# Perceiver block, pair loop: the keys' first remainder moved behind the context's low remainder in VectorE's order

## The chip, the cores and the metric

The kernel runs on one core of one Trainium2 chip. The metric is the device time of one execution in microseconds; the figure quoted for a kernel is the median of its runs.

## The reference, cut to what matters

Three layers follow each other, each added to x: cross attention to a context, self attention within 32 tokens, and a small mixture of experts. The change lies in the first.

```python
# x: (64, 32, 256); ctx_768: (64, 257, 192); 16 heads of 16
q = (layernorm(x) @ Wq + bq)                 # heads: (64, 16, 32, 16)
k = (ctx_768 @ Wk + bk)                      # heads: (64, 16, 257, 16)
v = (ctx_768 @ Wv + bv)
attn = softmax(clip(q @ k.T * 16**-0.5, -1e4, 1e4))
x = x + (attn @ v) @ Wo + bo
x = x + self_attention(layernorm(x))
x = x + experts(layernorm(x))
```

## The kernel before, in words

All matrix products that need it are made from two parts of each operand: a high part, rounded to the matmul format, and a low remainder (value minus high part). A product is then three passes: high by high, high by low, low by high (PASSES).

The cross attention runs in a **pair loop** (`over_pairs`, L622): 32 steps p = 0 to 31, two batches a = 2p and a + 1 in each, with i = p // 2 and j = p % 2. No planner orders it; the order of each engine is written out by hand in a `step(i, j, p)` per engine, and semaphores join the engines. In step p the engines attend with the two batches of pair p, project keys and values of pair p + 1, and transpose the context of pair p + 2:

- **The context of pair p + 2.** TensorE transposes channels 0 to 127 (`transpose_low`, L192) and channels 128 to 191 (`transpose_high`, L203) into the same PSUM bank psT, one after the other. ScalarE copies the high part out (`context_hi`, L164: part 0 is 128x512, part 1 128x256), then VectorE takes the remainder (`context_lo`, L176). Since the bank is shared, `transpose_high` waits until `context_lo` part 0 has read it: `pe.wait_ge(t_lo, n * 2 + 1)`.
- **The keys of pair p + 1.** TensorE writes psK[0] and psK[1] (`keys`, L218 and L223), ScalarE makes the high parts of both (`keys_hi`, L170), VectorE the remainders `keys_lo(..., 0)` and `keys_lo(..., 1)` (L180), 128x512 each.
- **The scores of batch b.** Half c of `scores` (L863) is six matmuls into the two banks psS; VectorE clips both banks to SC and takes the row maximum (`clip`, L769, two instructions with an accumulator read behind each). There is one set of psS banks, so scores wait for the clips of the half before: `reach(pe, clipped, (b * 2 + c) * 2)`. ScalarE takes the exponentials (L729), TensorE transposes them (L876), ScalarE and VectorE copy one bank each (`weights`, L736 and L775), and L886 multiplies with the values.
- **Once per two pairs**, VectorE finishes a group of four batches: `finish_first` (L788, L790) at the end of a step with j = 0, `finish_odd` (L798, L801) in the following step j = 1 behind the first clip, and `finish_scale` (L808, L810) in the step j = 0 after that.

TensorE's order in one step, from where the change bears on it: values L233 (swapped rows), `transpose_high` first half, scores of a + 1 half 1, `transpose_high` second half, values L242 and L233; then in the next step scores half 0, keys L218 and L223, transposes L876, scores half 1, and so on. The keys also wait for `context_lo` part 1 (`t_lo, n * 2 + 2`).

Of the kernel before, what the change touches and what calls it, by code (L numbers as in the profile page):

```python
# [38 lines left out]
def perceiver_kernel(nc, x, ctx, xwq, xbq, xwk, xbk, xwv, xbv, xwo, xbo, awq, abq, awk, abk, awv, abv,  # L39
                     awo, abo, w_in, w_out, w1, w2, w_gate, gate_bias, out):  # L40
    stack = ExitStack()
    with stack:
# [42 lines left out]
        with cross:  # L85
# [37 lines left out]
            NP = B // 2  # L123
# [17 lines left out]
            def reach(eng, s, value):  # L141

                if not isinstance(value, int) or value > 0:
                    eng.wait_ge(s, value)
# [28 lines left out]
            def context_lo(dve, n, k, part):  # L173
                cols, ps = CHANNELS[part]
                dve.wait_ge(t_hi, n * 2 + part + 1)
                nc.vector.tensor_tensor(TR[k][:, 1, cols], ps, TR[k][:, 0, cols].bitcast(f32), ALU.subtract).then_inc(t_lo, 1)  # L176

            def keys_lo(dve, n, k, c):
                dve.wait_ge(k_hi, n * 2 + c + 1)
                nc.vector.scalar_tensor_tensor(KR[k][:, c, 1, :, 0:LAST], psK[c].rearrange("p (x n) -> p x n", x=2), bk[:, c:c + 1],  # L180
                                               KR[k][:, c, 0, :, 0:LAST].bitcast(f32), ALU.add, ALU.subtract).then_inc(k_lo, 1)
# [80 lines left out]
            with pro:  # L262
# [44 lines left out]
                with nc.Block() as block:  # L307

                    @block.sync
                    def _(sp):  # L310
                        def load_x(b):
                            sp.dma_start(X[:, 4 * b:4 * b + 4, :], x_v[:, 4 * b:4 * b + 4, :]).then_inc(x_in[b], 16)

                        def load_kv(k, w):
                            sp.dma_start(kvraw[:, k, 0, :], w[0:P, :]).then_inc(kv_in[k], 16)
                            sp.dma_start(kvraw[0:64, k, 1, :], w[P:C, :]).then_inc(kv_in[k], 16)
                            sp.dma_start(kvraw[64:P, k, 1, :], w[P:C, :]).then_inc(kv_in[k], 16)

                        load_x(0)
                        sp.dma_start(wqraw[:], xwq.rearrange("(c p) n -> p c n", p=P)).then_inc(wq_in, 16)  # L320
                        load_context(sp, 0, 0)
                        load_kv(0, xwk)
                        load_x(1)
                        sp.dma_start(ctxl[:], ctx[:, LAST, :]).then_inc(cl_in, 16)
                        load_x(2)
                        load_kv(1, xwv)
                        load_context(sp, 1, 1)
                        load_x(3)
                        load_raw(sp)
# [292 lines left out]
            def over_pairs(eng, step):  # L622

                for j in range(2):
                    step(0, j, j)
                for p in range(2, NP - 2):
                    step(p // 2, p % 2, p)
                for j in range(2):
                    step(NG - 1, j, (NG - 1) * 2 + j)

            def before(p, n):
                return not isinstance(p, int) or p < n

            def after(p, n):
                return not isinstance(p, int) or p > n

            with nc.Block() as block:
# [123 lines left out]
                @block.vector  # L761
                def _(dve):
                    def clip(b, k, c):

                        dve.wait_ge(s_done, b * 2 + c + 1)
                        reach(dve, exp_done, (b - 1) * 4)
                        for r in range(2):
                            g = 2 * c + r
                            nc.vector.tensor_scalar(SC[k][:, g, :], psS[r][:, 0:S], -CLAMP, CLAMP, ALU.max, ALU.min,  # L769
                                                    accum_out=neg_max[k][:, g:g + 1]).then_inc(clipped, 1)  # L770

                    def weights(b, k):
                        reach(dve, pv_done, b - 1)
                        dve.wait_ge(pt_done, b + 1)
                        nc.vector.tensor_copy(PTs[k][:, 1, :], psP[1]).then_inc(pt_dve, 1)  # L775

                    def reciprocals(n, k, i):

                        dve.wait_ge(exp_done, n * 8 + 8)
                        if k == 0:  # L780
                            reach(dve, rst_ready, i)
                        nc.vector.reciprocal(recip[:, :, 2 * k:2 * k + 2], sums[k][:]).then_inc(recip_done, 1)

                    def finish_first(i):

                        vl = VLT[:, :, bass.ds(i * G, G)].unsqueeze(3).broadcast_to([P, DC, G, T])
                        dve.wait_ge(pst_ready, i + 1)
                        nc.vector.transpose(PLT[:].rearrange("p n q -> p (n q)"), PST[:].rearrange("p n r d -> p (n r d)")).then_inc(turned, 1)  # L788
                        dve.wait_ge(turned, i * 2 + 1)
                        nc.vector.tensor_tensor(parts[0][:].rearrange("p (c b) q -> p c b q", c=DC),  # L790
                                                PLT[:].rearrange("p (c b) q -> p c b q", c=DC), vl, ALU.mult).then_inc(fin_step, 1)

                    def finish_odd(i):

                        o = psO.rearrange("p (cb e q) -> p cb e q", e=2, q=T)
                        dve.wait_ge(fin_step, i * 3 + 1)
                        dve.wait_ge(pv_done, i * 4 + 4)
                        nc.vector.scalar_tensor_tensor(parts[1][:], o[:, :, 0, :], pair_mask[:, 0:1], parts[0][:],  # L798
                                                       ALU.mult, ALU.add).then_inc(fin_step, 1)
                        dve.wait_ge(fin_step, i * 3 + 2)  # L800
                        nc.vector.scalar_tensor_tensor(parts[0][:], o[:, :, 1, :], pair_mask[:, 1:2], parts[1][:],  # L801
                                                       ALU.mult, ALU.add).then_inc(fin_step, 1)

                    def finish_scale(i):

                        dve.wait_ge(fin_step, i * 3 + 3)
                        dve.wait_ge(rst_ready, i + 1)
                        nc.vector.transpose(RT[:].rearrange("p n q -> p (n q)"), RST[:].rearrange("p n r d -> p (n r d)")).then_inc(turned, 1)  # L808
                        dve.wait_ge(turned, i * 2 + 2)
                        nc.vector.tensor_tensor(OT[:, bass.ds(i, 1), :, :].rearrange("p a c t -> p (a c t)"),  # L810
                                                parts[0][:].rearrange("p cb q -> p (cb q)"), RT[:].rearrange("p n q -> p (n q)"),
                                                ALU.mult).then_inc(scaled, 1)

                    def step(i, j, p):
                        a = p * 2
                        clip(a, 0, 0)
                        if j == 0 and after(i, 1):
                            finish_scale(i - 2)
                        if j == 1 and after(i, 0):
                            finish_odd(i - 1)  # L820
                        if after(p, 0):
                            weights(a - 2, 0)
                        clip(a, 0, 1)
                        if after(p, 0):
                            reciprocals(p - 1, 1 - j, i)
                        if after(p, 0):
                            weights(a - 1, 1)
                        if before(p, NP - 1):
                            keys_lo(dve, p + 1, 1 - j, 0)
                        clip(a + 1, 1, 0)  # L830
                        if before(p, NP - 2):
                            context_lo(dve, p + 2, j, 0)
                        if before(p, NP - 1):
                            keys_lo(dve, p + 1, 1 - j, 1)
                        if j == 1 and i == NG - 1:
                            finish_scale(i - 1)
                        clip(a + 1, 1, 1)
                        if before(p, NP - 2):
                            context_lo(dve, p + 2, j, 1)
                        if j == 0 and after(i, 0):  # L840
                            finish_first(i - 1)

                    over_pairs(dve, step)
                    weights(B - 2, 0)
                    reciprocals(NP - 1, 1, NG)
                    weights(B - 1, 1)
                    finish_first(NG - 1)
                    finish_odd(NG - 1)
                    finish_scale(NG - 1)
# [921 lines left out]
```

## Time and profile before

| what | value |
|---|---|
| median of 3 runs | 647.09 us (646.69 to 648.39) |
| the profiled execution: its own time / its span | 647.86 us / 646.1 us |
| busy, PE / weight loads | 599.3 us (93%) / 516.4 us (80%) |
| busy, DVE | 518.7 us (80%) |
| busy, ACT / POOL | 420.8 us (65%) / 283.7 us (44%) |
| mean granted TensorE clock | 0.975 |

The span runs from the first to the last instruction. The pair loop takes roughly 40 to 345 us of it. PE is TensorE's matmuls, PEld its weight loads, DVE VectorE, ACT ScalarE, POOL GpSimd. Matmul ends are modelled and matmuls overlap, so the starts of PE and PEld rows tell more than their durations. On DVE and ACT an instruction may start before the recorded end of the one in front of it. Times in a timeline are rounded to 0.01 us.

### The profile page before, as it was taken

Reading aid. Unit: us, or ns where it says so; the run is one execution under the profiler, and the core shown is the slowest. Engines: PE = TensorE matmul, PEld = TensorE weight load, DVE = VectorE, ACT = ScalarE, POOL = GpSimd, SP = SyncE. Lnnn points to the kernel's source line nnn. Section 1 sums busy time; section 2 is a strip of 40 time slices with the busy share of each in tenths; the row PEclk is TensorE's granted clock in tenths of the full one; section 3 lists DMA queues with packets and bytes.
Section 4 is the critical chain, followed back from the end, with each engine's and each line's share of the span. In section 5 each row is a group of like instructions: output and inputs, shape, how many; then the busy total and the mean of one; then the engine's idle time right before and its main releaser. Section 6 shows DMA issues by size and latency. Waiting matters only on the chain. (4 is left out here: it accounts for less than half of the span.)

```text
span 646.1 us, 23455 instructions
## 1 busy us (share of the span) xinstructions
PE 599.3 (93%) x9051; PEld 516.4 (80%) x9051; DVE 518.7 (80%) x1576; ACT 420.8 (65%) x1144; POOL 283.7 (44%) x581
## 2 busy tenths in 40 slices
PE   4979999999999999999985899879999999999996
PEld 3769999999999999899975788757777777777774
DVE  5746888888888888888885876479999999999973
ACT  4738988888898889888882655335545455445432
POOL 4314535454543454454434341224555565555523
PEclk9999999999999999999995899879999999999999
DMA  8422122212211221121000000000000000000000
GB/s 232 147 74 49 46 53 59 57 44 56 59 48 41 60 59 49 48 60 48 19 8 18 2 1 2 1 2 10 10 10 10 10 18 11 9 11 9 11 18 16
DMA packets 46635, 24.09 MB, mean 37 GB/s; under 512 B 20860, under 2 KB 46016, under 8 KB 46528
## 3 DMA queue, kind: packets, MB, share of 16 engines
q1 hardware_dynamic: 46464, 22.62, 13.2%
q8 instruction: 72, 1.18, 0.8%
q14 instruction: 35, 0.29, 0.1%
q0 software_dynamic: 64, 0.00, 0.0%
HBM read 20.51 MB, written 2.10 MB: 35 GB/s over the span
## 5 line engine op out<-in xcount | busy, mean ns | idle before, releaser
L729 ACT ACTIVATE PR<-SC,neg_max 128x257 f32<-128x257 f32 x256 | 128.3, 511 | 0.0
L769 DVE TENSOR_SCALAR_CACHE_REDUCE SC<-pb 128x257 f32<-128x257 f32 x256 | 98.1, 421 | 24.6 <-PE pb L863 24.4
L863 PE MATMUL pb<-KR,QB 64*128 64x258 f32 x768 | 81.9, 303 | 0.6 <-PEq L307 0.5
L660 POOL COPY PL<-PR 128x4 f32<-128x4 f32 x64 | 12.4, 193 | 155.7 <-ACT PR L729 155.7
L775 DVE COPY PTs<-pb 128x512 f32<-128x512 f32 x64 | 44.3, 692 | 28.6 <-PE pb L876 28.2
L876 PE MATMUL pb<-ident,PR 64*128 64x64 f32 x1024 | 58.1, 228 | 4.0 <-ACT PTs L736 1.4
L863 PEld LDWEIGHTS pb<-KR,QB 64*128 64x128 f32 x768 | 60.6, 189 | 1.1 <-issue 1.0
L1536 ACT ACTIVATE weighted<-pb,gw 128x256 f32<-128x256 f32 x64 | 26.8, 472 | 51.9 <-PE pb L965 51.9
L233 PE MATMUL pb<-KVh,TR 64*128 64x256 f32 x512 | 57.2, 293 | 0.0
L965 PE MATMUL pb<-W2h,HTh 128*128 128x512 f32 x128 | 55.2, 431 | 0.3 <-ACT weighted L1536 0.2
L170 ACT ACTIVATE KR<-pb,bk 128x512 fp32r<-128x512 f32 x64 | 40.6, 686 | 18.5 <-PE pb L223 18.5
L729 ACT ACTIVATION_READ_ACCUMULATOR PR<-SC,neg_max 128x1 f32 x256 | 51.3, 200 | 0.0
L965 PE MATMUL pb<-W2h,HTl 128*128 128x512 f32 x128 | 50.8, 397 | 0.0
L965 PE MATMUL pb<-W2l,HTh 128*128 128x512 f32 x128 | 50.8, 397 | 0.0
L876 PEld LDWEIGHTS pb<-ident,PR 64*128 64x128 f32 x1024 | 45.2, 138 | 5.4 <-ACT PTs L736 2.5
L180 DVE SCALAR_TENSOR_TENSOR KR<-pb,bk,KR 128x512 fp32r<-128x512 f32 x64 | 47.5, 743 | 1.8 <-ACT KR L170 1.8
L218 PE MATMUL pb<-TR,KVh 64*128 64x512 f32 x256 | 48.8, 417 | 0.1
L233 PEld LDWEIGHTS pb<-KVh,TR 64*128 64x128 f32 x512 | 45.9, 187 | 3.1 <-issue 0.4
L736 ACT ACTIVATE PTs<-pb 128x512 f32<-128x512 f32 x64 | 38.3, 599 | 13.5 <-PE pb L876 13.5
L233 PE MATMUL pb<-KVl,TR 64*128 64x256 f32 x256 | 43.7, 279 | 0.0
L151 POOL TENSOR_TENSOR QB<-QTh,half_mask 128x256 fp32r<-128x256 f32 x64 | 39.4, 615 | 1.4 <-PE pb L863 1.4
L151 POOL TENSOR_TENSOR QB<-QTl,half_mask 128x256 fp32r<-128x256 f32 x64 | 39.4, 615 | 0.0
(247 smaller groups left out, 1886.7 us busy)
## 6 DMA issues: line engine op xcount, KB each, us to landing
CXl<-in_ctx_dram SPq DMA_DIRECT2D x64, 128.0 KB, 2.7
CXh<-in_ctx_dram SPq DMA_DIRECT2D x64, 64.0 KB, 2.8
X<-in_x_dram SPq DMA_DIRECT2D x4, 512.0 KB, 4.4
OT<-in_L_ffn_w_dram SPq DMA_DIRECT2D x16, 128.0 KB, 2.1
out_dram<-X SPq DMA_DIRECT2D x16, 128.0 KB, 1.7
QT<-n_L_ffn_w_shared_in_dram SPq DMA_DIRECT2D x1, 512.0 KB, 7.1
QT<-in_L_ffn_w_shared_dram SPq DMA_DIRECT2D x1, 512.0 KB, 7.2
wqraw<-in_L_xattn_Wq_dram SPq DMA_DIRECT2D x1, 256.0 KB, 4.2
```

What stands on the lines that cost most here:

```text
L151: last = nc.gpsimd.tensor_tensor(QB[k][:, part], src, msk, ALU.mult)
L170: nc.scalar.activation(KR[k][:, c, 0, :, 0:LAST], psK[c].rearrange("p (x n) -> p x n", x=2), ACT.Identity, bias=bk[:, c:c + 1]).then_inc(k ...
L180: nc.vector.scalar_tensor_tensor(KR[k][:, c, 1, :, 0:LAST], psK[c].rearrange("p (x n) -> p x n", x=2), bk[:, c:c + 1], KR[k][:, c, 0, :, 0 ...
L218: last = nc.tensor.matmul(psK[c], KV[w][ROWS[h], 0, 0, c * P:c * P + P], TR[k][ROWS[h], t, LOW], start=(phase, m) == (0, 0), stop=False, s ...
L233: last = nc.tensor.matmul(psP[x][:, D * kt:D * kt + D], TR[k][ROWS[h], t, o:o + P], KV[w][ROWS[h], 1, 0, :], start=(swapped, kt, m) == (1, ...
L729: nc.scalar.activation(PR[k][:, g, :], SC[k][:, g, :], ACT.Exp, bias=neg_max[k][:, g:g + 1], scale=-1.0, accum_out=sums[par][:, g, k:k + 1 ...
L736: nc.scalar.activation(PTs[k][:, kt, :], psP[kt], ACT.Copy).then_inc(pt_act, 1)
L769: nc.vector.tensor_scalar(SC[k][:, g, :], psS[r][:, 0:S], -CLAMP, CLAMP, ALU.max, ALU.min, accum_out=neg_max[k][:, g:g + 1]).then_inc(clip ...
L775: nc.vector.tensor_copy(PTs[k][:, 1, :], psP[1]).then_inc(pt_dve, 1)
L863: last = nc.tensor.matmul(psS[h][:, 0:SP_], q, KR[k][ROWS[h], c, kb, x, :], start=m == 0, stop=m == 2)
L876: last = nc.tensor.transpose(psP[kt][:, o:o + 64], PR[k][ROWS[h], g, P * kt:P * kt + P], ident[ROWS[h], ROWS[h]])
L965: last = nc.tensor.matmul(o, lhs[p], rhs[q], start=start and (a, m) == (0, 0), stop=stop and (a, m) == (n - 1, 2))
```

## The change

In VectorE's `step`, `keys_lo(dve, p + 1, 1 - j, 0)` moves from in front of `clip(a + 1, 1, 0)` to behind `context_lo(dve, p + 2, j, 0)`, directly in front of `keys_lo(..., 1)`. The two keys' remainders are then neighbours. No instruction is added or removed, no wait value changes, and no other engine's order changes.

```diff
                         if after(p, 0):
                             weights(a - 1, 1)
-                        if before(p, NP - 1):
-                            keys_lo(dve, p + 1, 1 - j, 0)
                         clip(a + 1, 1, 0)
                         if before(p, NP - 2):
                             context_lo(dve, p + 2, j, 0)
                         if before(p, NP - 1):
+                            keys_lo(dve, p + 1, 1 - j, 0)
                             keys_lo(dve, p + 1, 1 - j, 1)
                         if j == 1 and i == NG - 1:
                             finish_scale(i - 1)
                         clip(a + 1, 1, 1)
```

## Rows read from the trace of the kernel before

**Rows 1.** Windows, pairs 2 to 28: us, then PE, PEld, DVE, ACT, POOL busy, clock, DMA

```profile
66.74:319.05 252.31, 247.61 (x5220) 235.14 (x5211) 214.84 (x705) 222.05 (x651) 116.02 (x311) 1.00 0.20 51
```

**Rows 2.** Waits, 66 to 320 us: in total, times, longest

```profile
PEld pb L203 <- DVE TR L176: 9.9, 26, 0.4
```

**Rows 3.** Timeline, DVE: start, duration, instruction; pair 28's middle to pair 29's first clips

```profile
309.01 0.74 DVE L180 SCALAR_TENSOR_TENSOR KR<-pb,bk,KR 128x512 fp32r<-128x512 f32 x1
309.67 0.42 DVE L769 TENSOR_SCALAR_CACHE_REDUCE SC<-pb 128x257 f32<-128x257 f32 x1
...
310.36 0.69 DVE L176 TENSOR_TENSOR TR<-pb,TR 128x512 fp32r<-128x512 f32 x1
310.96 0.74 DVE L180 SCALAR_TENSOR_TENSOR KR<-pb,bk,KR 128x512 fp32r<-128x512 f32 x1
311.89 0.43 DVE L769 TENSOR_SCALAR_CACHE_REDUCE SC<-pb 128x257 f32<-128x257 f32 x1 [0.18 <-PE pb L863]
...
312.59 0.08 DVE L769 DVE_READ_ACCUMULATOR SC<-pb 128x1 f32 x1
312.59 0.42 DVE L176 TENSOR_TENSOR TR<-pb,TR 128x256 fp32r<-128x256 f32 x1
...
313.83 0.43 DVE L769 TENSOR_SCALAR_CACHE_REDUCE SC<-pb 128x257 f32<-128x257 f32 x1
...
314.53 0.08 DVE L769 DVE_READ_ACCUMULATOR SC<-pb 128x1 f32 x1
...
315.88 0.69 DVE L775 COPY PTs<-pb 128x512 f32<-128x512 f32 x1 [0.35 <-PE pb L876]
```

**Rows 4.** Timeline, ACT: the context's high part in pairs 27, 28 and 29

```profile
300.38 0.60 ACT L164 ACTIVATE TR<-pb 128x512 fp32r<-128x512 f32 x1
...
309.68 0.60 ACT L164 ACTIVATE TR<-pb 128x512 fp32r<-128x512 f32 x1
...
319.05 0.60 ACT L164 ACTIVATE TR<-pb 128x512 fp32r<-128x512 f32 x1
```

**Rows 5.** Timeline, PE and PEld, the same stretch of pairs 28 and 29

```profile
308.10 0.61 PE L863 MATMUL pb<-KR,QB 64*128 64x258 f32 x6
...
310.65 0.28 PE L233 MATMUL pb<-KVl,TR 64*128 64x256 f32 x2
311.10 0.20 PEld L203 LDWEIGHTS pb<-ident,CXh 64*128 64x128 f32 x2 [0.38 <-DVE TR L176]
...
312.99 0.18 PEld L863 LDWEIGHTS pb<-KR,QB 64*128 64x128 f32 x1
...
313.10 0.28 PE L863 MATMUL pb<-KR,QB 64*128 64x258 f32 x1
...
313.34 0.19 PEld L218 LDWEIGHTS pb<-TR,KVh 64*128 64x128 f32 x1
...
314.85 0.45 PEld L863 LDWEIGHTS pb<-KR,QB 64*128 64x128 f32 x6
```

**Rows 6.** Timeline, ACT and DVE, pair 0: VectorE waits for the context's high part

```profile
47.83 0.60 ACT L164 ACTIVATE TR<-pb 128x512 fp32r<-128x512 f32 x1 [2.25 <-PE pb L192]
...
48.46 0.69 DVE L176 TENSOR_TENSOR TR<-pb,TR 128x512 fp32r<-128x512 f32 x1 [0.22 <-ACT TR L164]
```

**Rows 7.** Timeline, PE, pair 2, where the transposes come soonest behind the values

```profile
67.94 0.28 PE L233 MATMUL pb<-KVl,TR 64*128 64x256 f32 x2
68.15 0.27 PE L203 MATMUL pb<-ident,CXh 64*128 64x64 f32 x1
```

**Rows 8.** Timeline, DVE, before the loop: two keys' remainders side by side

```profile
17.92 1.41 DVE L180 SCALAR_TENSOR_TENSOR KR<-pb,bk,KR 128x512 fp32r<-128x512 f32 x2 [0.81 <-ACT KR L170]
```

**Rows 9.** Timeline, DVE, the first clip after a pair with j = 1 (pair 28's start)

```profile
304.50 0.43 DVE L769 TENSOR_SCALAR_CACHE_REDUCE SC<-pb 128x257 f32<-128x257 f32 x1 [0.81 <-PE pb L863]
```

**Rows 10.** Timeline, DVE and PEld, pair 0: an accumulator read, and the scores' weight load behind it

```profile
41.87 0.08 DVE L769 DVE_READ_ACCUMULATOR SC<-pb 128x1 f32 x1
...
42.06 0.45 PEld L863 LDWEIGHTS pb<-KR,QB 64*128 64x128 f32 x6
```

## The prediction, made before the changed kernel was run

> **What bounds the kernel now.** I read the busy times by window first: in pairs 2 to 28 PE is busy for 247.61 of 252.31 us, with the clock fully granted [rows 1]. So TensorE sets the pace, and VectorE's order can change the time only where it makes TensorE wait, or ends such a wait. The list of waits then names the only one that recurs on TensorE: the weight load of `transpose_high` waits for `context_lo` part 0, 26 times, 9.9 us in total [rows 2]. The timelines of one pair show its place. I call T the start of `context_hi` part 0 on ScalarE (309.68), S that of `context_lo` part 0 on VectorE (310.36 = T + 0.68) [rows 3, 4]. The transposes start at 311.10 = S + 0.74, which is the end of `context_lo` (S + 0.69) and 0.05 of handover [rows 3, 5]. What is the wait worth? From the last values to the transposes there are 0.45 us here, and 0.21 in pair 2, where they come soonest [rows 5, 7]: about 0.24 us a pair. T recurs every 9.30 us out of a pair with j = 1 and every 9.37 us out of one with j = 0 [rows 4].
>
> **The change part by part.** Nothing is added or removed; one 128x512 instruction, which holds VectorE for 0.66 us (309.01 to 309.67), goes past two clips and `context_lo` [rows 3]. It issues no DMA and passes no queue but VectorE's own. Whether its own result is late: the remainder would end some 0.6 us behind S + 0.60, near 311.7, and its reader, scores half 0 of the next pair, loads at 312.99 [rows 3, 5]; it costs nothing.
>
> *What comes earlier.* The clips of half 0 can start at 309.01, since their scores (308.10, 0.61 long) are done at 308.71 [rows 5]; they take 0.69 as before and end the occupation at 309.70 [rows 3]. `context_lo` would be free to start 0.66 us sooner, but it needs `context_hi`, which ends at T + 0.60 = 310.28 [rows 4]. Where VectorE does wait for that instruction, it starts 0.63 us behind ScalarE's start [rows 6], against 0.68 now. So S comes at T + 0.63: the gain is 0.05 us a pair, not 0.66 and not the whole 0.24. VectorE idles the other 0.6 us in front of `context_lo`, where it used to do the moved work.
>
> *What comes later.* The moved 0.66 us now stands behind `context_lo`: remainder, remainder, two clips of half 1, `context_lo` part 1. From S: 0.60 to the first remainder (310.36 to 310.96), 0.66 and 0.66 for the two, so the clips start at S + 1.92 = T + 2.55, against 311.89 = T + 2.21 now, where they waited 0.18 for TensorE [rows 3]. The second clip's accumulator read starts 0.70 later and is 0.08 long [rows 3]: it ends at T + 3.33, against 312.67 = T + 2.99 now. VectorE is 0.34 us late from there on. Three instructions of TensorE wait on it:
>
> 1. Scores half 0 of the next pair need both clips. With 0.05 of handover their weight load can start at T + 3.38; now it starts at 312.99 = T + 3.31 [rows 5]. The load is 0.07 later, but now it runs 0.11 us ahead of its matmul (313.10) [rows 5], and that lead can shrink. Bounds: 0.05 us gained (all hidden, the earlier transposes kept) and 0.07 lost. I take 0.02 lost, as most of the lead can be given up but a matmul needs its weights.
> 2. The keys' loads need `context_lo` part 1, which ends at S + 2.62 + 0.42 = T + 3.67, with the handover T + 3.72, against 313.34 = T + 3.66 now [rows 3, 5]. That is no later than the first point already makes it, so nothing is added.
> 3. Scores half 1 of the next pair need the clips of its half 0. After a pair with j = 0, `finish_first` stands between: from `context_lo` part 1 (312.59) to the end of the read (314.53 + 0.08) it is 2.02 us, and that clip at 313.83 shows no wait for TensorE [rows 3]. So the read ends at S + 2.62 + 2.02 = T + 5.27, the load starts at T + 5.32, against 314.85 = T + 5.17 now [rows 5]: 0.15 us lost, in which the 0.02 of point 1 is contained. There is no matmul lead to speak of to hide it. After a pair with j = 1 there is no `finish_first`, the clip waits 0.81 us for TensorE [rows 9], and the 0.34 vanish in that wait.
>
> TensorE has no other slack, so what it loses moves everything behind it, and the next T with it. Pairs 2 to 29 count, 28 in all, 14 of each kind (in pair 0 `context_lo` already waits for ScalarE [rows 6], pair 1 is left out with it, and pair 30 has no `context_lo`). The sum: 14 × 0.15 + 14 × 0.02 = 2.4 us longer. The profiled execution's span of 646.1 becomes 648.5; its own time was 647.86, which is 0.77 above the median of 647.09. The difference is laid on the median: 649.5 us.
>
> *Bounds of the handover.* No row shows TensorE waiting for an accumulator read. The nearest from above is pair 0, from a read's end (41.95) to a load at 42.06, 0.11 us, which may be mere order of work [rows 10]; the nearest from below is ScalarE to VectorE, 0.03 (48.43 to 48.46) [rows 6]. With 0.11 and no lead given up, the points become 0.13 and 0.21: 14 × 0.21 + 14 × 0.13 = 4.8 us. With 0.03 and everything hidden in point 1: 14 × 0.13 − 14 × 0.05 = 1.1 us. I take 0.05, the handover from VectorE to TensorE itself.
>
> *Neighbours on VectorE.* The moved instruction gets new neighbours. Two remainders side by side took 1.41 us, so the second began 0.67 behind the first, before the first's recorded 0.74 were over [rows 8], and a clip begins 0.66 behind a remainder [rows 3]. The Trainium skill's page "VectorE: DVE Perf Modes" says under "The DRAIN you can't avoid" that the next instruction does not start until the pipe is empty, and under "Two Vector instructions with no wait between them" that only one it calls held has to wait for all earlier ones, by where its operands start; by the first, each of the five would take its recorded duration, and the sum would be that of rival D; by the second and by these rows it is 2.4.
>
> **The rivals.**
>
> - **A, the whole wait goes (faster).** If `context_lo` could really use the freed 0.66 us, TensorE's wait of 0.24 would vanish and the clips of half 1 would start as soon as their scores: 28 × 0.24 = 6.7 us, 640.4 us. For it: the wait list names VectorE, not ScalarE [rows 2]. Against it: `context_hi` ends only 0.08 in front of S [rows 3, 4]. It decides if T itself comes 0.1 or more earlier. Chance 0.05.
> - **B, the gates are absorbed (no change).** Weight loads run ahead, and TensorE swallows both delays; then 28 × −0.05 = −1.4 us at one end, and about +1.1 at the other: 645.7 to 648.2, middle 647.0. For it: 0.15 us is little beside the overlap of TensorE's matmuls. Against it: PE at 98% has nothing to swallow it with. Chance 0.27.
> - **C, VectorE becomes the bound (more than 4.8 us slower).** The 0.34 us reach the copies of the weights (L775) too, which TensorE needs next. Against it: such a copy waits 0.35 us for TensorE just where VectorE is latest, which is just enough [rows 3]. All 0.34 in 28 pairs would be 9.5 us, 656.6 us. Chance 0.06.
> - **D, each neighbour drains in full.** Five starts at recorded durations make the chain from S to the read's end 0.69 + 0.74 + 0.74 + 0.42 + 0.43 + 0.08 = 3.10, not 2.70: 0.40 more in every pair, 28 × 0.40 + 2.4 = 13.6 us, 660.7 us. The rows of neighbours speak against it. Chance 0.02.
>
> **How the numbers follow.** The forecast case, 1.1 to 4.8 us slower, has the remaining 0.60. The range runs from 645.7, the low end of B, to 651.9, the high end of the forecast; A, C and D, 0.13, are left out. A measurement of this kernel can tell about 0.3% from no change, 1.9 us. Slower by more: C, D and some 0.42 of the forecast's 0.60, as 2.4 lies just above 1.9: 0.50. Within: the rest of the forecast and nearly all of B: 0.44. Faster: A and a little of B: 0.06.
>
> **What would show it.** In the changed profile, VectorE idles about 0.6 us in front of L176 (128x512) and the releaser named is ACT L164; S lies 0.63 behind T. TensorE's wait at L203 is still there, 0.3 to 0.4 us a load. New: TensorE's loads for L863 wait for DVE L769, a little in every pair, 0.1 us or more in every second. T to T is near 9.52 us out of a pair with j = 0 and 9.32 out of one with j = 1. The prediction is wrong if the L203 wait is gone (A), if L863 starts at its old distance from T (B), or if L876 waits for DVE L775 (C).

## The result and the profile after

| | before | changed |
|---|---|---|
| median of 20 runs each | 647.95 us (646.27 to 649.42) | 649.86 us (647.28 to 652.60) |
| ratio, 95% interval | | 1.0025 (1.0015 to 1.0035) |
| profiled execution: its time / its span | 647.86 / 646.1 us | 652.60 / 650.9 us |

The change made the kernel slower by 0.25%, which is 1.6 us (the two medians differ by 1.9), a little less than the 2.4 us forecast. The profiled execution is the slowest of its 20, so its span must be taken apart before it is read. Line numbers behind VectorE's step are one lower than before (the scores are L862, the transposes L875). First the windows of the changed kernel: one at the start of the loop, and pairs 2 to 28 (from T of pair 2 to T of pair 29; columns as in [rows 1], the short one with PE alone, granted clock, DMA share and GB/s).

```profile
50.00:52.00 2.00, 2.00 (x21) 0.50 0.00 0
...
69.22:323.34 254.12, 250.53 (x5215) 238.20 (x5206) 213.28 (x704) 221.96 (x650) 115.92 (x311) 1.00 0.20 50
```

The same 27 pairs took 252.31 us before [rows 1] and take 254.12 now: 1.8 us more, at full clock in both. The other 3.0 us of the span lie elsewhere. TensorE's first scores of the loop start at 41.29 instead of 40.50 (0.8). From 50 to 54 us the clock is at half, 1.2 GHz, where the kernel before had the whole 2.4. The kernel before has a half-clock stretch too, behind 2 us without a matmul (44 to 46 us), but a shorter one: by the granted clock of the windows of 2 us around it (0.65, 0.50), about 3.4 us, against about 6.8 in the changed kernel (0.57, 0.50, 0.50, 0.73, from 48 us on), where TensorE had been busy for 1.6 of the 4 us from 44 to 48. By these figures 3.4 us more at half the clock cost 1.7, and T of pair 2 moves from 66.74 to 69.22 in all. The last 0.5 lie behind T of pair 29. The clock at the loop's start differs between executions and kernels: the run with only j = 1 changed, below, has the longer half-clock stretch too, and a time like that of the kernel before. I don't count it as the change's; the granted clocks of all executions, further down, bear this out.

The list of waits of the changed kernel, 66 to 320 us (in total, times, longest):

```profile
DVE TR L176 <- ACT TR L164: 14.3, 27, 0.6
...
PEld pb L203 <- DVE TR L176: 8.3, 24, 0.3
DVE SC L769 <- PE pb L862: 6.4, 13, 0.7
```

VectorE has a new wait in front of `context_lo`, and it is for ScalarE, 0.53 us a time. TensorE's wait at L203 shrank from 9.9 to 8.3 us [rows 2] and did not go. Here is the middle of pair 28 again; first ScalarE, whose L164 gives T:

```profile
313.88 0.60 ACT L164 ACTIVATE TR<-pb 128x512 fp32r<-128x512 f32 x1
```

VectorE, same stretch:

```profile
314.51 0.69 DVE L176 TENSOR_TENSOR TR<-pb,TR 128x512 fp32r<-128x512 f32 x1 [0.53 <-ACT TR L164]
315.12 1.40 DVE L180 SCALAR_TENSOR_TENSOR KR<-pb,bk,KR 128x512 fp32r<-128x512 f32 x2
316.44 0.42 DVE L769 TENSOR_SCALAR_CACHE_REDUCE SC<-pb 128x257 f32<-128x257 f32 x1
...
317.12 0.08 DVE L769 DVE_READ_ACCUMULATOR SC<-pb 128x1 f32 x1
317.12 0.42 DVE L176 TENSOR_TENSOR TR<-pb,TR 128x256 fp32r<-128x256 f32 x1
...
317.93 0.42 DVE L790 TENSOR_TENSOR part<-PLT,VLT 128x256 f32<-128x256 f32 x1
318.27 0.42 DVE L769 TENSOR_SCALAR_CACHE_REDUCE SC<-pb 128x257 f32<-128x257 f32 x1
...
318.96 0.08 DVE L769 DVE_READ_ACCUMULATOR SC<-pb 128x1 f32 x1
```

TensorE's weight loads, same stretch:

```profile
315.25 0.20 PEld L203 LDWEIGHTS pb<-ident,CXh 64*128 64x128 f32 x2 [0.34 <-DVE TR L176]
...
317.32 0.45 PEld L862 LDWEIGHTS pb<-KR,QB 64*128 64x128 f32 x6
...
319.15 0.45 PEld L862 LDWEIGHTS pb<-KR,QB 64*128 64x128 f32 x6
```

S is T + 0.63, against T + 0.68 [rows 3, 4]. The load of scores half 0 has moved from T + 3.31 to T + 3.44, that of half 1 from T + 5.17 to T + 5.27 [rows 4, 5]. Both follow an accumulator read's end (317.20, 319.04) by 0.11 to 0.12 us, and so do their like in the other pairs: in pairs 2 to 28 the median of the half 1 load behind `finish_first` is T + 5.28, against T + 5.16 before, 0.12 later. The clip at 318.27 shows no wait in the list and starts right behind `finish_first`'s product, 0.34 us after it. In the kernel before, the same two are 0.44 apart (313.39 to 313.83 [rows 3]), and there the clip follows the last matmul of the scores it reads, which ends at 313.79:

```profile
313.39 0.42 DVE L790 TENSOR_TENSOR part<-PLT,VLT 128x256 f32<-128x256 f32 x1
...
313.51 0.28 PE L863 MATMUL pb<-KR,QB 64*128 64x258 f32 x1
```

### The profile page after: what moved, and what is told of

It reads as the page before. It is cut to its first block and busy times, and to the rows that moved or that the text cites. A ratio compares the mean times of both kernels' runs of the same rounds, so it can differ in the third digit from the quotient of the medians.

```text
span 650.9 us, 23455 instructions
## 1 busy us (share of the span) xinstructions
PE 605.0 (93%) x9051; PEld 522.0 (80%) x9051; DVE 517.0 (79%) x1576; ACT 420.8 (65%) x1144; POOL 283.6 (44%) x581
## 5 line engine op out<-in xcount | busy, mean ns | idle before, releaser
L769 DVE TENSOR_SCALAR_CACHE_REDUCE SC<-pb 128x257 f32<-128x257 f32 x256 | 97.7, 419 | 16.7 <-PE pb L862 16.6
L862 PE MATMUL pb<-KR,QB 64*128 64x258 f32 x768 | 81.4, 308 | 0.5 <-PEq L307 0.5
L875 PE MATMUL pb<-ident,PR 64*128 64x64 f32 x1024 | 58.1, 227 | 4.0 <-ACT PTs L736 1.4
L862 PEld LDWEIGHTS pb<-KR,QB 64*128 64x128 f32 x768 | 57.7, 189 | 1.4 <-issue 0.8
L875 PEld LDWEIGHTS pb<-ident,PR 64*128 64x128 f32 x1024 | 47.0, 138 | 5.4 <-ACT PTs L736 2.5
L176 DVE TENSOR_TENSOR TR<-pb,TR 128x512 fp32r<-128x512 f32 x64 | 35.5, 555 | 16.2 <-ACT TR L164 16.2
L218 PE MATMUL pb<-TR,KVh 64*128 64x512 f32 x256 | 46.8, 424 | 0.1
L180 DVE SCALAR_TENSOR_TENSOR KR<-pb,bk,KR 128x512 fp32r<-128x512 f32 x64 | 44.8, 743 | 1.6 <-ACT KR L170 1.6
```

The costliest lines, as they stand in the source:

```text
L218: last = nc.tensor.matmul(psK[c], KV[w][ROWS[h], 0, 0, c * P:c * P + P], TR[k][ROWS[h], t, LOW], start=(phase, m) == (0, 0), stop=False, s ...
L862: last = nc.tensor.matmul(psS[h][:, 0:SP_], q, KR[k][ROWS[h], c, kb, x, :], start=m == 0, stop=m == 2)
L875: last = nc.tensor.transpose(psP[kt][:, o:o + 64], PR[k][ROWS[h], g, P * kt:P * kt + P], ident[ROWS[h], ROWS[h]])
```

## The experiments

I call the time from T to the next T the interval of a pair. Intervals are the sharpest measure here, since one profile holds 27 of them; they are read off the L164 rows (128x512) of each profile, pairs 2 to 28, as medians of the 14 or 13 of a kind, since in seven of the nine profiles one or more intervals are 0.15 us or more longer than their neighbours. Before: 9.34 out of a pair with j = 0, 9.33 out of one with j = 1. Changed: 9.46 and 9.33.

### One parity at a time

```diff
-                        if before(p, NP - 1):
+                        if j != 0 and before(p, NP - 1):
                             keys_lo(dve, p + 1, 1 - j, 0)
                         clip(a + 1, 1, 0)
...
+                        if j == 0 and before(p, NP - 1):
+                            keys_lo(dve, p + 1, 1 - j, 0)
```

This is the run with only j = 0 changed:

> The new order only in steps with j = 0, the old one in steps with j = 1. Theory (the late clips of scores half 0 behind finish_first hold TensorE): pairs with j = 0 recur after 9.46 us as in the changed kernel, pairs with j = 1 after 9.32 to 9.33 as in the kernel before; 14 x 0.12 = 1.7 us over the kernel before. Rival (each late VectorE step costs the same in every pair, 2.0 us over 28 pairs): half of it, 1.0 us. Rival (the extra time lies in the half-clock stretch at the start of the loop, the order of the pairs being nothing): intervals as before, and a time within its noise.

and with 0 and 1 exchanged in both conditions, the run with only j = 1:

> The new order only in steps with j = 1, the old one in steps with j = 0. Theory (finish_first): intervals of 9.34 out of pairs with j = 1 and 9.34 out of pairs with j = 0, 14 x 0.02 = 0.3 us over the kernel before, which is no difference that can be measured. Rival (the same cost in every pair): 1.0 us. Rival (start of the loop): within the noise, intervals as before.

Only j = 0: ratio to the kernel before 1.0022 (1.0007 to 1.0037), 1.4 us; intervals 9.46 and 9.33. Only j = 1: 0.9998 (0.9988 to 1.0008); intervals 9.33 and 9.34. So the cost is in the pairs with `finish_first`, it is all there, and the pairs without it pay 0.01 us at most. The rivals of an equal cost in every pair, and of the loop's start, fall.

### finish_first moved away, whole and in part

```diff
                         if j == 1 and after(i, 0):
+                            finish_first(i - 1)
                             finish_odd(i - 1)
...
-                        if j == 0 and after(i, 0):
-                            finish_first(i - 1)
```

> The changed kernel, and finish_first of the group moved from the end of the step with j = 0 to behind the first clip of the next step, in front of finish_odd. Theory: the clips of scores half 0 no longer stand behind it, so the j = 0 interval falls from 9.46 to about 9.34 and the kernel is 14 x 0.12 = 1.7 us faster than the changed one, 0.3 us from the kernel before. Rival (the gate is at scores half 0, through the clips of half 1, which finish_first doesn't touch): no change from the changed kernel, 9.46. A further rival (the copy of the weights behind finish_odd comes late instead): 9.46 or more, and TensorE's transposes L875 wait for VectorE's L775.

Measured: 1.0063 (1.0043 to 1.0082) of the kernel before, 0.4% slower than the changed one; intervals 9.54 and 9.32. The intervals account for 14 × 0.20 = 2.8 of these 4.1 us; the rest is likely the clock, whose mean over the six executions is 0.970, against 0.974 of the kernel before (the two executions at 0.975 take 651.1 us, 3.0 above those of the kernel before at that clock). This is the further rival of the expectation, and the gate opened all the same. The load of half 1 (300.09) is back at T + 5.14, with T at 294.95; what came in its place is in the timeline of that run:

```profile
301.13 0.60 ACT L736 ACTIVATE PTs<-pb 128x512 f32<-128x512 f32 x1 [0.37 <-PE pb L874]
...
301.64 0.68 DVE L775 COPY PTs<-pb 128x512 f32<-128x512 f32 x1
...
302.39 0.35 PEld L874 LDWEIGHTS pb<-ident,PR 64*128 64x128 f32 x8 [0.47 <-issue]
```

The two copies of one pair of banks were released together; ScalarE's starts at 301.13, VectorE's at 301.64, 0.51 late behind `finish_odd`, whose second half starts at 301.24, and TensorE's transposes wait 0.47 for it, though the trace names no releaser. Four finishing instructions in a row are too much in front of that copy. So the next run moves only the product:

```diff
                         if j == 1 and after(i, 0):
+                            finish_product(i - 1)
                             finish_odd(i - 1)
```

`finish_product` is the wait for the transpose and the `tensor_tensor` of `finish_first` (L789 and L790); the transpose stays at the end of the step with j = 0.

> The changed kernel; of finish_first only the product (L790 in the kernel before, 0.44 us) moves behind the first clip of the next step, the transpose stays. Theory (clip gate of scores half 1 behind finish_first, and in the run with all of it moved 0.5 us of late weights copy in its place): the half 1 load returns to T + 5.15, the copy is late by 0.1 or less, the interval out of j = 0 falls from 9.46 to 9.34 to 9.40, 0.8 to 1.7 us faster than the changed kernel. Rival (what lengthens the j = 0 interval is not that gate): 9.46 or more, no faster than the changed kernel.

Measured: 0.9995 (0.9981 to 1.0009) of the kernel before; intervals 9.35 and 9.33. The half 1 load (297.04) lies at T + 5.14. In the profile the product stands at its new place, and the copy starts at T + 6.21, as good as the T + 6.20 of the kernel before [rows 3, 4] (T is 291.90 here):

```profile
296.73 0.42 DVE L793 TENSOR_TENSOR part<-PLT,VLT 128x256 f32<-128x256 f32 x1
...
298.11 0.68 DVE L775 COPY PTs<-pb 128x512 f32<-128x512 f32 x1
```

With the same order as the changed kernel in all else, one instruction taken from in front of one clip, which had held VectorE for 0.34 us, brings 0.11 of the 0.12 us back. That shows the gate: clips of half 0, behind `finish_first`.

### What keeps context_lo from starting early

```diff
-                        exponentials(a, 0, p, j, (0,))
                         if before(p, NP - 2):
                             context_hi(act, p + 2, j, 0)
-                        exponentials(a, 0, p, j, (1, 2, 3))
+                        exponentials(a, 0, p, j, (0, 1, 2, 3))
```

On the changed kernel:

> The changed kernel, and on ScalarE context_hi part 0 moved in front of the first exponential of batch a, so that T comes 0.49 us sooner. Theory (ScalarE's context_hi is what keeps context_lo from using the 0.66 us that VectorE has free): context_lo starts about 0.5 us sooner, TensorE's wait at L203 goes nearly whole, and both clip gates open before they are needed; 28 x 0.24 = 6.7 us faster than the kernel before, intervals of 9.10 us. Rival (TensorE then waits for something next in line, or the transposes are bound by another work of TensorE): an interval of 9.3 or more, no gain over the kernel before.

Measured: 636.34 us, 0.9816 (0.9796 to 0.9836) of the kernel before: 12 us faster, nearly twice what I had priced. Intervals 8.98 and 8.84. No wait at L203 is left in its list of waits. TensorE, in a pair of that run (PEld, with the last loads of the values in front):

```profile
292.02 0.19 PEld L233 LDWEIGHTS pb<-KVl,TR 64*128 64x128 f32 x2
...
292.15 0.13 PEld L203 LDWEIGHTS pb<-ident,CXh 64*128 64x128 f32 x1
```

and its window over pairs 2 to 28, columns as in [rows 1]:

```profile
67.51:308.50 240.99, 240.84 (x5206) 233.62 (x5209) 217.10 (x704) 217.84 (x649) 117.36 (x314) 1.00 0.22 53
```

TensorE is now busy for 240.84 of 240.99 us. The same matmuls counted as 247.61 us of busy time in the kernel before [rows 1]: of the 11.3 us that these pairs became shorter, 6.8 had been in time that the profile shows as busy. So a busy share of 98% did not mean that only 2% could be gained. On the kernel before, the same ScalarE edit:

> The kernel before (old order on VectorE) with context_hi part 0 in front of ScalarE's first exponential. Theory (two gates stand in front of context_lo, 0.05 us apart in the kernel before: VectorE's own order and ScalarE's context_hi; only with both gone does the loop shorten): VectorE still reaches context_lo 1.95 us behind the start of its copy of the weights, so nothing moves: intervals 9.32 and 9.34, the time of the kernel before within 0.3%. Rival (ScalarE's order alone gave the 12 us, and VectorE's new order is worth nothing or less): about 636 us.

Measured: 1.0001 (0.9985 to 1.0017), intervals 9.34 and 9.33. Its timeline:

```profile
300.21 0.69 DVE L774 COPY PTs<-pb 128x512 f32<-128x512 f32 x1 [0.39 <-PE pb L875]
...
302.17 0.69 DVE L176 TENSOR_TENSOR TR<-pb,TR 128x512 fp32r<-128x512 f32 x1
```

`context_hi` starts well ahead now, at 301.01, 1.16 us in front of `context_lo` instead of 0.68 [rows 3, 4], and `context_lo` is where it was: 1.96 us behind VectorE's copy, the time of VectorE's own order (copy, remainder, two clips). So neither order alone shortens the loop: ScalarE's alone is worth nothing, VectorE's alone costs 1.6 us, and both together gain 12.

### The two findings joined

The changed kernel, `context_hi` early, and the product later:

> The changed kernel with context_hi early on ScalarE, and the same product later. Theory: the interval out of j = 0, 8.98 with context_hi early alone, falls to 8.85 to 8.90; 1.0 to 1.8 us faster than that, some 635 us. Rival (the copy of the weights, which waits only 0.21 us there, comes late instead): 8.98 or more and 636 us or above.

Measured: 635.11 us, 0.9798 (0.9772 to 0.9823) of the kernel before; the intervals out of j = 0 fall from 8.98 to 8.87, as expected. The medians of the two fast kernels, 636.34 and 635.11 from 5 runs each, differ by 1.2 us, and their intervals against the kernel before overlap; that the second is the better one rests on the profile. It is the fastest version found here.

## Why the prediction was right

- **The time itself.** 649.5 us was forecast and 649.86 measured, closer than the working earns. The median of 3 runs that it was laid on, 647.09, was 0.86 below the median of 20 (647.95), and that is luck: 2.4 us laid on the latter would have given 650.35. What can be compared is the difference, 2.4 forecast against 1.6 to 1.9. By the prediction's own line at 1.9 us the outcome was "within", to which it gave 0.44, not "slower by more" (0.50); 20 runs of each kernel tell it from no change all the same (from 1.0 us up).
- **What comes earlier.** S at T + 0.63, VectorE idle in front of it, ScalarE named as releaser: as forecast (0.53 us idle against 0.6). The gain of 0.05 us a pair is all that the change could collect.
- **Point 1, scores half 0.** Forecast: load 0.07 later, 0.02 of it felt. Measured: load 0.13 later, 0.01 felt. The load was mis-sized by the handover: behind an accumulator read it is 0.11 to 0.12 us, the upper bound taken from pair 0 [rows 10], not the 0.05 of an ordinary instruction. That the matmuls' lead would swallow it held even so: the lead shrank from 0.11 to 0.03 us (317.32 to 317.35), and the first matmul came 0.05 later.
- **Point 2, the keys' loads.** The first comes at 317.67 = T + 3.79, 0.13 later than before and not the 0.06 of the forecast, but again just as late as point 1 makes it, and without a wait in the list. By the loads of the weights' transposes (318.76 = T + 4.88, before 314.61 = T + 4.93) nothing is left of it. No run tested it alone.
- **Point 3, scores half 1 behind `finish_first`.** Forecast: load at T + 5.32, 0.15 us lost in each of 14 pairs. Measured: T + 5.27, and 0.12 us. Two errors cancel in part, by luck. The handover is 0.06 longer. But the stretch from `context_lo` part 1 to the end of the read takes 1.92 us (317.12 to 319.04) and not 2.02: from the product to the clip it is 0.34 now and was 0.44. The 0.10 were not VectorE's work: in the kernel before, that clip had followed the scores it reads (matmul end 313.79, clip 313.83), a wait too short for the list. This is the mis-sized term: 14 × 0.12 + 14 × 0.01 = 1.8 us, against 14 × 0.15 + 14 × 0.02 = 2.4. The loop's window says 1.8, the ratio 1.6.
- **Pairs with j = 1 hide the 0.34 us.** Right, by the run with only j = 1; the clip's wait for the scores there, 0.81 us before [rows 9], is 0.49 on average in the list above (6.4 us, 13 times).
- **Where it would show.** I expected waits of L863 for DVE L769 in the list; none is there. The gates show only as positions relative to T, since each delay is 0.1 us.
- **Rival A.** The mechanism is real, and its condition, that T itself comes sooner, was the right one; its price was wrong by half. I took 0.24 us a pair from the matmuls' starts, 0.45 against 0.21 in pair 2 [rows 5, 7]. But pair 2 was no free case: its transposes start at 68.15, and `context_lo` had started at 67.41, again 0.74 in front. In the run without the wait, from the last loads of the values to that of the transposes it is 0.13 us (292.02 to 292.15); in the kernel before it is 0.57 (310.53 to 311.10, the row below). The difference of 0.44 is near the 0.49 by which the interval of j = 1 fell; the other 0.05 is not accounted for.

```profile
310.53 0.19 PEld L233 LDWEIGHTS pb<-KVl,TR 64*128 64x128 f32 x2
```

- **Rivals B, C and D.** B is what happens at half 0 and in pairs with j = 1, not at half 1. C did not occur in the changed kernel, and it is what the whole move of `finish_first` ran into: the copy of the weights had waited 0.35 us for TensorE in the kernel before [rows 3], and two instructions more were laid in front of it. D is refuted: two remainders took 1.40 us side by side, and the clip began 0.66 behind the second's start (315.12 + 0.66 + 0.66 = 316.44). By the Trainium skill's page "VectorE: DVE Perf Modes", section "Two Vector instructions with no wait between them", only an instruction that it calls held has to wait for the earlier ones, and these, whose operands all start at the first partition, are not held. The trace agrees.

One rival was left by the profiles: that the longer half-clock stretch at the loop's start is itself the change's work. The granted clocks of all executions speak against it. Their mean is 0.974 in the 20 of the changed kernel and in the 46 of the kernel before that were taken beside the experiments. And at one and the same mean clock, 0.975, 6 executions of the changed kernel took 649.9 us on average and 33 of the kernel before 648.1: 1.8 us apart, as in the loop's window. With only j = 0 changed it is 649.8 (5 executions), with only j = 1 647.9 (8).

What stays open: why the half-clock stretch is about twice as long in some profiles as in others.

## What to carry to other kernels

Before an instruction is moved to let a later one start sooner, look at that later one's other input: here a second gate, ScalarE's, opened only 0.05 us before the one that was taken away, so the move collected 0.05 of a possible 0.45 us, and its cost, work now in front of other waits, came in full. Two orders that look useless or harmful alone can be the two halves of one gain, so when a wait only changes its releaser, move the new releaser too before giving up the first edit. And price a wait from a case that is shown to be free of it, not from the neighbour that waits least, and in the weight loads, which start first: between the kernel before and the run without the wait, the loads give 0.44 us and the matmuls' starts 0.33 (0.45 against 292.14 to 292.26), where the interval fell by 0.49.

## What the runs showed of the hardware

From the end of an accumulator read on VectorE to the weight load of TensorE that waits for it, it is 0.11 to 0.12 us (317.20 to 317.32, 319.04 to 319.15, and the same in all pairs of the changed kernel where this gate is the last), where the end of `context_lo` and the load behind it are 0.05 apart (315.20 to 315.25). And a weight load that came 0.13 us later in every pair cost the loop only 0.01 us, where its matmul had been running 0.11 behind it [rows 5]; the load of half 1, whose matmul had been only 0.03 behind it (314.85 to 314.88), came 0.12 later and cost all of it.
